# A pair's root added on GpSimd alone, parts of a maximum turned four slots later, and another order in the projection

**Trace summary.** How to read it: one execution, slowest core, us unless ns; L and a number is a source line. 1 busy time by engine, 2 the same in 40 slices (tenths; PEclk the granted TensorE clock), 3 DMA queues, 4 the chain that set the end, 5 groups by cost and what they waited for, 6 DMA issues and landing times. The chain is left out here.

```text
span 3802.2 us, 46645 instructions
## 1 busy us (share of the span) xinstructions
PE 2737.6 (72%) x15484; PEld 1189.7 (31%) x15484; DVE 2600.8 (68%) x4599; ACT 2810.5 (74%) x3161; POOL 1916.1 (50%) x1242
## 2 busy tenths in 40 slices
PE   6777687777878877877787787777787646574746
PEld 3444332222222222222222222222222125463635
DVE  5777687778837787873788787478887334636464
ACT  4556498888999888889899899989998933323242
POOL 4555365656766665656566577656666601001010
PEclk9889798898888988888899988889998767676867
DMA  2355700302022020201203020300000040202000
GB/s 77 107 138 132 165 12 9 49 2 37 12 37 45 12 46 2 38 11 40 42 12 47 2 38 11 69 15 18 3 4 5 2 109 18 66 0 66 0 22 22
DMA packets 140242, 146.72 MB, mean 39 GB/s; under 512 B 48912, under 2 KB 118160, under 8 KB 140048
## 3 DMA queue, kind: packets, MB, share of 16 engines
q1 hardware_dynamic: 140048, 144.22, 17.0%
HBM read 91.76 MB, written 52.43 MB: 38 GB/s over the span
## 5 line engine op out<-in xcount | busy, mean ns | idle before, releaser
L1416 DVE TENSOR_REDUCE b_mxp<-b_side 128x1 f32<-128x512 f32 (+3 forms) x1600 | 902.5, 606 | 250.9 <-PE b_side L1161 131.0
L1246 ACT ACTIVATE b_E<-b_score 128x1024 f32<-128x1024 f32 x960 | 847.9, 898 | 236.0 <-PE b_score L1119 139.9
L1313 POOL TENSOR_TENSOR b_EH<-b_A 128x1024 f32<-128x1024 f32 (+3 forms) x320 | 521.0, 1638 | 966.8 <-DVE b_A L1428 952.8
L1328 POOL TENSOR_TENSOR b_A<-b_A,b_M 128x1024 f32<-128x1024 f32 (+3 forms) x320 | 664.7, 2096 | 13.7 <-ACT b_A L1273 13.7
L1428 DVE TENSOR_SCALAR b_A<-b_side 128x512 f32<-128x512 f32 (+1 forms) x640 | 381.9, 633 | 230.3 <-PE b_side L1174 227.3
L1143 PE MATMUL b_out<-b_E,b_V 128*17 128x512 f32 (+3 forms) x3840 | 517.4, 615 | 1.2 <-ACT b_E L1246 1.2
L1318 POOL TENSOR_TENSOR b_A<-b_A,b_EH 128x1024 f32<-128x1024 f32 (+3 forms) x160 | 377.8, 2382 | 6.9 <-ACT b_EH L1254 6.9
L1161 PE MATMUL b_side<-b_KS,k_QS 102*128 102x512 bf16 (+3 forms) x800 | 290.6, 384 | 124.4 <-DVE b_mxp L1416 87.1
L1382 DVE TENSOR_TENSOR b_A<-b_A,b_EH 128x1024 f32<-128x1024 f32 (+3 forms) x160 | 302.8, 1930 | 83.8 <-ACT b_EH L1254 83.7
L1267 ACT ACTIVATE b_A<-b_A,k_eps_dis,k_root 128x1024 f32<-128x1024 f32 (+1 forms) x320 | 352.0, 1156 | 0.0
L1625 POOL TENSOR_TENSOR c_XN<-c_XN,c_beta 128x256 f32 x64 | 51.0, 825 | 561.3 <-DVE c_XN L1697 561.3
(11 more groups left out here) (222 smaller groups left out, 4961.3 us busy)
## 6 DMA issues: line engine op xcount, KB each, us to landing
parts<-a_TS SPq DMA_DIRECT2D x32, 768.0 KB
k_QS<-parts SPq DMA_DIRECT2D x120, 128.0 KB
b_QS<-parts SPq DMA_DIRECT2D x72, 128.0 KB
v_dram<-a_V SPq DMA_DIRECT2D x16, 544.0 KB, 3.0
b_V<-v_dram SPq DMA_DIRECT2D x16, 544.0 KB, 4.8
a_X<-x SPq DMA_DIRECT2D x16, 512.0 KB, 6.6
y_dram<-b_YT SPq DMA_DIRECT2D x64, 128.0 KB, 2.0
c_Y<-y_dram SPq DMA_DIRECT2D x4, 2048.0 KB, 8.3
```

The source lines that it names most:

```text
L1246: a.activation(E[:, n % 2, 2 * half:2 * half + 2, c0:QT], score[half][:, :, c0:QT], ACT.Exp).then_inc(e_ready, 1)
L1313: g.tensor_tensor(hyp_tile(EH, n, half), x, x, ALU.mult).then_inc(sq_done, 1)
L1328: ins = g.tensor_tensor(x, x, M[:, hh, c0:QT], ALU.subtract)
L1416: v.tensor_reduce(mxp[:, j * G + h, c:c + 1], src[:, 0:wide], AX_X, ALU.min if g == HYP_G else ALU.max).then_inc(side_free, 1)
```

**Starting point.**

| | before |
|---|---|
| median of 3 runs | 3807.15 us |
| profiled execution, its own time | 3804.03 us |
| its span | 3802.2 us |
| TensorE matmuls busy | 2737.6 us (72%) |
| VectorE busy | 2600.8 us (68%) |
| ScalarE busy | 2810.5 us (74%) |
| GpSimd busy | 1916.1 us (50%) |
| projection, 0 to 420 us | VectorE 310.1, ScalarE 231.5, GpSimd 211.2, TensorE 289.5 us busy |
| experts, 3075 to 3802.2 us | VectorE 374.2, ScalarE 219.9, GpSimd 51.0, TensorE 414.6 us busy |
| additions of the root, VectorE (L1382) | 160, 302.8 us, mean 1930 ns |
| additions of the root, GpSimd (L1318) | 160, 377.8 us, mean 2382 ns |

**Reference program.**

```python
def _hyp_attn(q, k, v, curv):
    eps = 1e-06
    tq = jnp.sqrt(1.0 / curv + jnp.sum(q * q, axis=-1, keepdims=True))
    tk = jnp.sqrt(1.0 / curv + jnp.sum(k * k, axis=-1, keepdims=True))
    inner = jnp.einsum('bhtd,bhsd->bhts', q, k) - tq * jnp.swapaxes(tk, -1, -2)
    arg = jnp.maximum(-curv * inner, 1.0 + 1e-07)
    dis = jnp.sqrt(1.0 / curv) * jnp.arccosh(arg)
    scores = 1.0 / (eps + dis) + _causal_bias(q.shape[-2], k.shape[-2], q.dtype)
    return jnp.einsum('bhts,bhsd->bhtd', jax.nn.softmax(scores, axis=-1), v)
...
x = x + _layernorm(_L0_attn_ref(_layernorm(x, axis=-1), ...), axis=-1)
x = x + _layernorm(_L0_ffn_ref(_layernorm(x, axis=-1), ...), axis=-1)
```

**Change tried.** Three things change. GpSimd adds the root for all four heads of a unit in one instruction (128 x 2048 for a full unit), and VectorE's addition with its semaphore goes; the plan no longer counts 1.5 us of side load for it. The "rows" tasks of a maximum are put four and five slots behind its "split", and the tile is due that much earlier. In the projection, VectorE computes the lengths before its first rotation and moves its low parts and evacuations among the other work; ScalarE normalizes earlier.

```diff
-        load[where["root", n // 2] + 1 + n % 2] += ADD_US
...
-                due = chain[b, qt] if g == HYP_G else plain_slot(b, g, qt, 0) - 3
+                due = chain[b, qt] if g == HYP_G else plain_slot(b, g, qt, 0) - 4 - ROWS_LATER
...
         for task in tile[3]:
+            if task[0] == "rows":
+                at = split_at[task[1:4]] + ROWS_LATER + task[4]
+                flow[at].append(task)
+                load[at] += MISC_US
+                continue
...
             @block.vector    # projection
+                    if mid:
+                        lengths(m - 1)
                     if m < NGRP:
                         rotate(now)
                     if mid:
-                        lengths(m - 1)
                         factors(m - 1)
...
             @block.scalar    # projection
                     if m >= 2:
                         evacuate(out)
+                    if m + 1 < NGRP:
+                        normalize(now + U)
+                        normalize(now + U + 1)
                     if m < NGRP:
                         copy_v(now + 1)
                         squares(now + 1)
...
                 def distance(n):
                     x = hyp_tile(A, n)
-                    act.wait_ge(sum_dve, n + 1 + TWO)
                     act.wait_ge(sum_pool, n + 1 + TWO)
                     a.activation(x, x, ACT.Ln).then_inc(ln2_done, 1)
...
                 def square(n, half):
-                    if half == 0:
-                        pool.wait_ge(sum_dve, n + 1)
-                    else:
-                        pool.wait_ge(sum_pool, n + 1)
+                    pool.wait_ge(sum_pool, n + 1)
...
                 def add_root(n):    # GpSimd
                     pool.wait_ge(root_done, n + 1)
-                    x = hyp_tile(A, n, 1)
-                    g.tensor_tensor(x, x, hyp_tile(EH, n, 1), ALU.add).then_inc(sum_pool, 1)
+                    x = hyp_tile(A, n)
+                    g.tensor_tensor(x, x, hyp_tile(EH, n), ALU.add).then_inc(sum_pool, 1)
...
-                def add_root(n):    # VectorE
-                    dve.wait_ge(root_done, n + 1)
-                    x = hyp_tile(A, n, 0)
-                    v.tensor_tensor(x, x, hyp_tile(EH, n, 0), ALU.add).then_inc(sum_dve, 1)
```

More of the change, by code:

```diff
@@ L75 @@
 SIDE_SHARE, EARLY_US, EARLY = 0.87, 3.0, 6
-TAKE_US, ADD_US, CHUNK_US, CHUNK_COL, SPLIT_US, MISC_US = 0.68, 1.5, 0.17, 1.04e-3, 2.0, 0.69
+TAKE_US, CHUNK_US, CHUNK_COL, SPLIT_US, MISC_US = 0.68, 0.17, 1.04e-3, 2.0, 0.69
+ROWS_LATER = 4
 ACT_US, ACT_COL, TABLE_US = 0.18, 0.83e-3, 2.6
@@ L145, in task_time @@
         return CHUNK_US + CHUNK_COL * ((j + 1) * P if c == qt else QT)
-    return {"split": SPLIT_US, "rows": MISC_US}[task[0]]
+    return SPLIT_US
 def side_plan(passes, where):
@@ L195, in side_plan @@
     s, left = 0, EARLY_US
+    split_at = {}
     while tiles:
@@ L209, in side_plan @@
             flow[s].append(task)
+            if task[0] == "split":
+                split_at[task[1:4]] = s
             left -= task_time(task)
@@ L623, in _ @@
                         evacuate(out + 1)
+                    if m < NGRP:
+                        rotate(now + 2)
                     if m + 2 < NGRP:
                         variance(m + 2)
[L626 to L629, removed]
                     if mid:
@@ L632, in _ @@
                         low(old + 1)
+                    if m >= 2:
+                        evacuate(out + 2)
                     if m + 2 < NGRP:
                         normal(m + 2)
+                    if mid:
+                        low(old + 2)
                     if m < NGRP:
@@ L637, in _ @@
                     if mid:
-                        low(old + 2)
+                        low(old + 3)
                     if m >= 2:
                         evacuate(out + 3)
-                    if mid:
-                        low(old + 3)
             @block.scalar
@@ L739, in _ @@
                         high(old + 3)
+                    if m + 1 < NGRP:
+                        normalize(now + U + 2)
                     if m < NGRP:
@@ L742, in _ @@
                         squares(now + 2)
+                    if mid:
+                        middle(old)
+                        middle(old + 1)
                     if m + 1 < NGRP:
-                        normalize(now + U)
-                        normalize(now + U + 1)
+                        normalize(now + U + 3)
                     if m >= 2:
@@ L749, in _ @@
                         deviation(m + 2)
-                    if mid:
-                        middle(old)
-                        middle(old + 1)
                     if m + 1 < NGRP:
                         copy_x(now + U)
+                    if mid:
+                        middle(old + 2)
+                        middle(old + 3)
                     if m < NGRP:
@@ L757, in _ @@
                         squares(now + 3)
[L758 to L763, removed]
                     if m >= 2:
@@ L884, in block_attend @@
     splits = [t for t in order if t[0] == "split"]
+    split_slot = {t[1:]: s for s in range(SLOTS_ALL) for t in flow[s] if t[0] == "split"}
+    for older, newer in zip(splits, splits[2:]):
+        rows = ("rows", *older[1:], MAX_HEADS[older[2]] // 2 - 1)
+        assert order.index(rows) < order.index(newer)
     tile_of = {(b, g, qt): n for n, (_, b, g, qt) in enumerate(ends)}
@@ L944, in block_attend @@
             sem, ["rz_ready", "split_step", "least_done", "hyp_dve", "hyp_act", "mask_step"])
-        sq_done, root_done, sum_dve, sum_pool, ln2_done, ln3_done, rec_done, sub_done = map(
-            sem, ["sq_done", "root_done", "sum_dve", "sum_pool", "ln2_done", "ln3_done", "rec_done", "sub_done"])
+        sq_done, root_done, sum_pool, ln2_done, ln3_done, rec_done, sub_done = map(
+            sem, ["sq_done", "root_done", "sum_pool", "ln2_done", "ln3_done", "rec_done", "sub_done"])
         def hyp_unit(n):
@@ L1355, in _ @@
                 dve.sem_inc(side_free, TWO)
-                dve.sem_inc(sum_dve, TWO)
                 for bank in obank:
@@ L1461, in _ @@
                 for s in range(SLOTS_ALL):
[L1462 to L1465, removed]
                     for tile, end in enumerate(ends):
```

**Predicted.** The prediction took ScalarE to set the pace in attention, where the change mostly acts. From 3807 us it took 90 for score waits, added 45 for GpSimd's addition and took 8 for the projection: 3754, given as 3755 us, range 3695 to 3825.

**Outcome.** Run time went up by 1.9%.

The changed kernel took 3881.79 us (median of 4 runs, 3878.90 to 3883.49) beside 3807.27 us of the kernel before: a ratio of 1.0194, 95% interval 1.0177 to 1.0212, so 74.5 us slower. The profiled execution has a span of 3880.6 us (3802.2 before).

What follows compares the result with a forecast made beforehand.

Steps and rivals of the forecast that it cites:

- ScalarE sets attention's pace: Attention: ScalarE is busy 2359 of the stage's 2655 us, its largest losses being waits for scores, 139.9 and 82.1 us.
- the term of 90 us for shorter waits for scores: Attention: ScalarE's 222 us of waits for scores fall by 35 to 45 per cent, some 90 us.
- the 94.2 us of TensorE's waiting at the turns: Attention: with turns four slots behind their split, TensorE's 94.2 us wait on VectorE's split should nearly vanish.
- The lateness of the sum on GpSimd: Attention, before ScalarE's logarithm: GpSimd's sum 3.1 us late, partly recovered; counted as 45 us of cost over 56 full pairs.
- the 0.8 us for each full pair: Attention: cost counted per full pair for GpSimd's later sum, over 56 full pairs, 45 us in all.
- the projection's order: Projection: its new order of work gives 8 us of gain.
- The strongest rival: Attention: addition 3.1 us late in all 56 full pairs, 174 us, ending near 3880; slower by over 0.2% had chance 0.20.

**Why the prediction was wrong.**

The forecast was 3755 us, at most 3825; measured were 3881.8 us, beside 3807.3 before. The main cause of the measured slowdown is the length of GpSimd's instruction. Made one instruction for a whole unit, the addition of the root lasts 4.52 us in a full unit, and a tiny VectorE instruction that meets it takes up to 4.48 us instead of 0.17; before, with half units, the longest was 2.37 us. These tiny instructions are the steps of a split, which cuts a row maximum into three bfloat16 parts, and of the largest scores of the hyperbolic heads. TensorE's side tasks (a chunk is a part of a row maximum) wait for the first, the scores stand behind these, and ScalarE waits for the scores and, directly, for the largest scores. With nothing but the addition cut into two instructions the changed kernel went from 3881.8 to 3829.4 us, and with the old plan of side tasks from 3854.9 to 3782.2 us: 52 and 73 us. The second cause is the plan: with the plan of before put back the time fell by 27 us (addition in one instruction) or 47 us (in two). With both undone the kernel was 27 us faster than before (3809.6 on the same chip). One order of adding up the change is thus: 27 us of gain, 73 lost to the whole instruction, 27 to the plan.

Point by point:

- That ScalarE sets attention's pace and loses its time on scores was right: its busy time in attention stayed the same (2354 and 2357 us), its waits for scores, for the sum of argument and root and for the largest scores grew by 100 us, the stage by 98.6.
- The step that failed is the term of 90 us for shorter waits for scores, on the reasoning that VectorE would have less to do. These waits rose from 233 to 271 us. VectorE did lose 303 us of additions, and with the addition in halves and the old plan the waits fell, to 183 us, 50 of the 90. In the old plan the whole instruction brought them back to 229, and the new plan took them to 271. The splits were held longer (their instructions 129.3 us in sum before, 187.9 after), and the plan, which no longer counted the addition, packed chunks into the room: counted in the program's own list of tasks, its densest stretch of 40 slots holds 115 chunks where the old plan's held 93, and three stretches hold none where the old plan's held 28 to 30. With VectorE's addition put back into that plan the kernel took 3944.3 us, so the room was used up, not left free.
- That the 94.2 us of TensorE's waiting at the turns (where a maximum's parts become rows of the queries) would go was right by the letter, 6.8 us are left. But the wait moved to the chunks, 168.6 to 270.9 us: the split keeps VectorE from freeing a side bank wherever the turn stands. Both waits together went from 262.8 to 277.7 us, and to 245.7 with the addition in halves. With the turns back where they were, halves on GpSimd and the old plan, TensorE waited 117.7 us at the turns, in the fastest kernel of all.
- The lateness of the sum on GpSimd was sized well: 45 us forecast, and ScalarE's waits for it went from 7.1 to 44.5 us, 37 more. There was luck in this, since the 0.8 us for each full pair was judged and not worked out. But undoing it pays nothing: with the distance pass one place later that wait fell to 6.4 us and the time rose by 8 us, as the scores took its place.
- For the projection's order 8 us of gain were forecast; attention's first exponential came 17.1 us earlier. All seven kernels with the new order start it at 414.0 to 417.3 us, whatever their addition and plan, against 433.4 before; no run put the old order back alone.
- The strongest rival, an addition late by 3.1 us in all 56 full pairs with a time near 3880, hit the time by another road and so by luck: the lateness is a quarter of its 174 us, and the holding, which neither side priced, makes up the rest together with the plan. The sign of it stood in the trace of before: GpSimd's two half additions took 5.66 us beside VectorE's and 4.63 alone. The prediction read that as a cost of VectorE's addition, which would vanish; it is a cost of the two engines meeting, and VectorE's tiny instructions still met GpSimd.

The Trainium skill, page "SBUF — State Buffer", section "Who interferes with whom", says that VectorE and GpSimd share a pair of SBUF ports, that a VectorE instruction in a two-port mode, or one with two SBUF inputs beside a GpSimd instruction that reads SBUF, contends for it, and that whoever issues first gets it for the whole instruction while the other blocks fully. This trace agrees: each of the 121 tiny instructions over 0.4 us ends within 0.06 us of a GpSimd instruction's end. By the same section a `tensor_reduce` never contends, and an instruction with at most one SBUF input outside the two-port modes doesn't either. Here the split's first step, a reduction, never took more than 0.22 us, though 25 of the 32 lay wholly inside a GpSimd instruction, and copies of 128 x 512 out of PSUM took 0.69 us each, 0.693 at the longest.

Left open: which part of the plan costs the 27 to 47 us, the load no longer counted or the turns moved with their earlier due slot. Worked out from the program's list, the denser chunks come from the load alone: with it counted again and the turns left where the change put them, the densest stretch is back from 115 to 95 chunks and the three empty ones hold 28 to 30. Their price in time was not tried apart. TensorE's mean granted clock in attention was 0.87 of full speed before, 0.85 in the changed kernel and 0.86 with halves, and its busy time there 28 us longer in the changed kernel than before; no run sets apart whether this is more than a consequence of the waits.

**What to carry to other kernels.**

Work moved to GpSimd cost VectorE here less by its total than by the length of one instruction: before moving, look for tiny VectorE instructions on the way to other engines, and keep GpSimd's instructions short (two halves for one whole gave 52 to 73 us; four quarters gave no more that could be told, while GpSimd itself took 35 us longer and ScalarE waited 28 us longer for the sum). When a cost is dropped from a static plan, the plan fills the room; keep the plan for the first measurement and change it on its own. And 303 us taken off an engine that isn't the bottleneck bought almost nothing in the stage: with the addition in halves and the old plan ScalarE's score waits fell by 50 us (233 to 183), its wait for the later sum rose by 55 (7.1 to 61.9), and attention kept its length, 2625 us beside 2627; 16 of the 27 us that this kernel gained came from the projection.

**What the runs showed of the hardware that was not expected.**

- A VectorE instruction that waits for GpSimd gets its turn between two GpSimd instructions that follow each other at once: with the addition in 4.5, 2.3 and 1.2 us pieces the median of the same 128 x 16 instruction was 4.42, 2.27 and 1.19 us. It isn't always so: with halves one cast took 5.14 us, longer than two pieces: it waited through the rest of one and two more.
- The holding also meets plain arithmetic with two operands in SBUF (`TENSOR_TENSOR`, up to 4.47 us), not only copies and casts.
- GpSimd pays as well: its subtractions took 664.7 us in sum before and 642.6 with VectorE's addition gone, and 669.7 once VectorE's addition was put back.
